# One sample at a time in the late part of the last chunk's interaction

## The diff under test

The late part makes one product for each sample, with slots 0 to 25 as the 26 weight columns, in the four strips in turn. Sample g of strip s is now sample 32 s + g of the chunk, where it was one of a pair. The copies out follow. The wait for the cleared pad slots goes from the late part.

```diff
-    assert BLOCKS * 2 * LATE_COLUMNS <= BANK
+    assert BLOCKS * LATE_COLUMNS <= BANK
...
             r0, r1 = tiles
             count = F - 1 if r1 == TILES else MOVED
-            found = wide[:, 0, 0:BLOCKS * 2 * LATE_COLUMNS].rearrange("p (g u n) -> p g u n", u=2, n=LATE_COLUMNS)
+            found = wide[:, 0, 0:BLOCKS * LATE_COLUMNS].rearrange("p (g n) -> p g n", n=LATE_COLUMNS)
             for s in strips:
-                b0 = s // 2 * 2 * BLOCKS + s % 2
                 for j in quadrants:
                     n = QUADS * (r0 - TILES + LATE_TILES) + j
-                    last = copy(pairs[QUAD * j:QUAD * j + count, LASTC, r0:r1, b0:b0 + 2 * BLOCKS - 1:2],
-                                found[QUAD * s:QUAD * s + count, :, s % 2, n:n + QUADS * (r1 - r0 - 1) + 1:QUADS]
+                    last = copy(pairs[QUAD * j:QUAD * j + count, LASTC, r0:r1, s * BLOCKS:(s + 1) * BLOCKS],
+                                found[QUAD * s:QUAD * s + count, :, n:n + QUADS * (r1 - r0 - 1) + 1:QUADS]
                                 .rearrange("p g r -> p r g"))
...
                 if part == 0:
-                    pe.wait_ge(s_padded, 2)
                     for e in range(2):
...
                 for g in range(part * (BLOCKS // 2), (part + 1) * (BLOCKS // 2)):
-                    for u in range(QUADS // 2):
-                        last = nc.tensor.matmul(wide[2 * QUAD * u:2 * QUAD * (u + 1), 0,
-                                                     g * 2 * LATE_COLUMNS:(g + 1) * 2 * LATE_COLUMNS],
-                                                two_samples(u, g, 0, QUAD).rearrange("d o t -> d (o t)"),
-                                                two_samples(u, g, LATE, F), start=True, stop=True)
+                    for s in range(QUADS):
+                        last = nc.tensor.matmul(wide[QUAD * s:QUAD * s + F - 1, 0, g * LATE_COLUMNS:(g + 1) * LATE_COLUMNS],
+                                                of_sample(LASTC, s, g, 0, F - 1),
+                                                of_sample(LASTC, s, g, LATE, F), start=True, stop=True)
```

## The program it belongs to

```python
e = jnp.stack([tbl_0[ids[:, 0]], ..., tbl_26[ids[:, 26]]], axis=1)   # 512 x 27 x 128, float32
z = einsum('bnd,bmd->bnm', e, e)[:, i, j]        # i, j = triu_indices(27, k=1)
h = jnp.concatenate([z.reshape(512, -1), dense_ctx], axis=1)         # 512 x 367
h = jnp.maximum(h @ W_top1 + b_top1, 0.0)        # 512
h = jnp.maximum(h @ W_top2 + b_top2, 0.0)        # 256
y = h @ W_top3                                   # 1
```

## The kernel as it stood

| | |
|---|---|
| time, median of 3 runs | 109.89 us (108.92 to 110.5) |
| the profiled execution: its own time, its span | 108.75 us, 106.9 us |
| TensorE matmul, weight load busy | 97.7 us (91%), 86.8 us (81%) |
| VectorE, ScalarE, GpSimd busy | 75.2 us, 55.4 us, 67.2 us |
| granted TensorE clock | 1.00 |
| chain that ended last, by engine | GpSimd 53%, TensorE 19%, issue 17%, DMA 5% |

### Profiler output for the unedited kernel

How to read it: one execution, slowest core, us unless ns; L and a number is a source line. 1 busy time by engine, 2 the same in 40 slices (tenths; PEclk the granted TensorE clock), 3 DMA queues, 4 the chain that set the end, 5 groups by cost and what they waited for, 6 DMA issues and landing times.

```text
span 106.9 us, 3699 instructions
## 1 busy us (share of the span) xinstructions
PE 97.7 (91%) x1554; PEld 86.8 (81%) x1554; DVE 75.2 (70%) x197; ACT 55.4 (52%) x154; POOL 67.2 (63%) x75
## 2 busy tenths in 40 slices
PE   3998999999999499999999889999993699999993
PEld 3865888888888399999889679899881699999991
DVE  2199999999997999953573696373169788281732
ACT  4143827957944930400973695331166997181731
POOL 2787777777777777777777777777777774000000
DMA  1999998966971279322222222222211322000000
GB/s 21 247 257 268 235 248 227 270 155 167 235 143 49 52 224 411 112 61 63 55 55 58 59 55 64 71 54 51 55 55 49 78 60 67 8 0 6 0 0 0
DMA packets 4872, 11.62 MB, mean 109 GB/s; under 512 B 2100, under 2 KB 2236, under 8 KB 4728
## 3 DMA queue, kind: packets, MB, share of 16 engines
q1 hardware_dynamic: 2680, 6.93, 23.5%
q0 software_dynamic: 2176, 4.46, 17.2%
HBM read 11.24 MB, written 0.00 MB: 105 GB/s over the span
## 4 chain that ended last, share of the span: by engine, by line
POOL 53%; PE 19%; issue 17%; DMA 5%; ACT 2%; POOLq 1%; DVE 0%
POOL rows L435 53%; PE acc L596 5%; PE wide L586 4%; PE acc L634 3%; DMA rows<-in_tbl_dram,idx 3%; ACT pairs L287 2%; DMA idx<-in_ids_dram 2%; PE wide L570 2%; PE tp L596 2%; POOLq L125 1%; PE tp L519 1%; PE acc L642 1%; PE tp L532 1%; ACT embT L275 0%; PE tp L570 0%
## 5 line engine op out<-in xcount | busy, mean ns | idle before, releaser
L435 POOL DMA_INDIRECT rows<-in_tbl_dram,idx x68 | 66.4, 977 | 21.8 <-issue 20.1
L459 PE MATMUL acc<-onehot,high 125*128 125x512 f32 x48 | 18.2, 399 | 0.6 <-ACT high L903 0.4
L459 PE MATMUL acc<-onehot,low 125*128 125x512 f32 x48 | 17.3, 390 | 0.0
L506 PE MATMUL acc<-onehot,high 125*128 125x256 f32 x64 | 16.7, 297 | 0.0
L747 DVE TENSOR_SCALAR onehot<-wanted,rownum 125x1024 fp32r<-125x1024 f32 x24 | 16.4, 750 | 0.0
L287 DVE COPY pairs<-wide 26x64 f32<-26x64 f32 (+2 forms) x52 | 11.0, 211 | 7.7 <-PE wide L551 4.6
L506 PE MATMUL acc<-onehot,low 125*128 125x256 f32 x64 | 15.7, 283 | 0.0
L903 ACT CAST high<-table 125x1024 fp32r<-125x1024 f32 x10 | 10.3, 1049 | 9.1 <-PE acc L459 7.2
L596 PE MATMUL acc<-pairs,w_sb 128*128 128x128 f32 x112 | 14.0, 278 | 0.4 <-ACT embT L922 0.4
L596 PEld LDWEIGHTS acc<-pairs,w_sb 128*128 128x128 f32 x112 | 13.0, 192 | 0.6 <-issue 0.5
L764 DVE TENSOR_TENSOR low<-table,high 125x512 fp32r<-125x512 f32 x20 | 12.6, 686 | 0.8 <-ACT high L903 0.8
(11 more groups left out here) (61 smaller groups left out, 110.0 us busy)
## 6 DMA issues: line engine op xcount, KB each, us to landing
table<-in_tbl_dram SPq DMA_DIRECT2D x10, 448.0 KB
rows<-in_tbl_dram,idx POOLq DMA_INDIRECT x68, 4.3
w_sb<-in_w_dram SPq DMA_DIRECT2D x1, 1024.0 KB, 4.6
table<-in_tbl_dram SPq DMA_DIRECT2D x10, 52.0 KB
w_sb<-in_w_dram SPq DMA_DIRECT2D x1, 512.0 KB, 5.9
pairs<-in_dense_dram SPq DMA_DIRECT2D x4, 8.0 KB
pairs<-stage SPq DMA_DIRECT2D x4, 8.0 KB
pairs<-stage SPq DMA_DIRECT2D x4, 10.5 KB
```

The costliest lines, as they stand in the source:

```text
L435: pool.indirect_dma_start(row(c, t), None, gathered[t - K], bass.IndirectOffsetOnAxis(ap=idx[:, c, t - K:t - K + 1].bitcast(U32), axis=0), ...
L459: return nc.tensor.matmul(acc[:, pick_bank(p, t), :], part[:, p % 2, t, k, :], onehot[:, (HOT[p] + k) % HOTBUFS, t, :], start=start, stop= ...
L506: last = nc.tensor.matmul(acc[:, pick_bank(p, t), cols], part[:, p % 2, t, k, :], onehot[:, (HOT[p] + k) % HOTBUFS, t, cols], start=(k == ...
```

## Forecast, written ahead of the run

TensorE was taken to bound the kernel's end after the last gather. 109.9 us less 0.6 gave 109.3 us, set to 109.2 us because the earlier profiled run was below its median; range 108.3 to 110.2 us.

## On the chip

The kernel now needs 1.2% more time.

| | before | after |
|---|---|---|
| time, median of 21 runs | 109.70 us | 111.19 us |
| profiled execution: own time, span | 108.75, 106.9 us | 110.10, 108.3 us |
| instruction records | 3,699 | 3,955 |
| granted TensorE clock, mean of the profiled run | 1.00 | 0.984 |
| late part of the interaction | 3.84 us | 4.57 us |

The ratio after to before is 1.0117, 95% interval 1.0079 to 1.0155: slower, by less than 2%. It leaves out each kernel's runs that are over 1.5% above its fastest; the medians of all 21 are 1.5 us apart.

What follows compares the result with a forecast made beforehand.

Steps and rivals of the forecast that it cites:

- TensorE alone sets the end from 93 us on: After the last gather, transposes from 93.07 us: the chain of waits holds only TensorE until the last small copy.
- the late part's length reaches the end one for one: Late interaction, 3.84 us before: a change of its length should reach the end fully; 0.2 to 0.8 us less.
- weight columns set the pace: Late interaction: 26 weight columns take 11.7 to 14.1 ns a record, for 30 ns with 64; total columns give 3.1 us.
- this pace could be multiplied by 256: Late interaction: 256 records at 11.7 ns are 3.0 us, at 14.1 ns 3.6 us, against 3.84 us.
- quick records outrunning their supply: Late interaction, rival: 1.5 us of issue idle on 3.0 us gives 4.5 us, ending at 110.5 us; no separate chance given.
- the copies out would not change: Copies out of the late interaction's bank: same number and size, new strides; nothing put down for them.

Runs made afterwards that it cites:

- second profile: The changed kernel run again unaltered, beside more runs of the kernel before: median 111.57 us of 6 runs against 109.35 us of 11, ratio 1.0184.

## Looking back

### Why the prediction was wrong

The forecast was 109.2 us, range 108.3 to 110.2 us, from a late part of the last chunk's interaction that would get 0.2 to 0.8 us shorter. The measured median was 111.19 us for 109.70 us, a ratio of 1.0117 with an interval of 1.0079 to 1.0155.

**The main cause.** The late part now has 256 matmul and 256 weight-load records, at 8.7 ns a pair. The program comes to TensorE in packets of about 256 records (the page counts 12 packets for TensorE's 3,108 records before, and 13 for 3,364 after). The profiled run of the changed kernel used the records up at 96.07 us, stood still for 2.07 us with "issue" as the only reason, and went on at 98.15 us, 2.3 us after the packet that began at 95.8 us. The pause more than eats the 1.35 us that the quicker records win (3.84 us less the 2.03 + 0.46 us of busy time): the late part took 4.57 us for 3.84, and 4.73 us in a second profile. With the first half alone done one sample at a time there was no pause and the late part took 3.15 us, though its packet began in the same 0.2 us of the run (95.4 to 95.6 us) as in the kernel with all products single; with 64 matmul records and their weight loads put in ahead of it in the changed kernel, the pause came exactly 64 matmul records earlier. Doing all products one at a time but leaving sample order, copies and the wait for the pad slots as they were brought the same pause, 2.08 us, so none of these three is needed for it.

The Trainium skill, Runtime: NRT & Kernel Launch, section "Instruction fetch mechanics", describes refills in 16 KiB blocks of 256 instructions, and calls the cost of a block border mostly hidden. The trace agrees with the block (0.21 MB in 13 packets). That the cost is mostly hidden held for the kernel before, where the one idle time of TensorE's matmuls put down to issue was 0.62 us, and not for the changed one, which paid 2.07 us at one border.

**The second part: the clock.** Behind the pause TensorE's granted clock was 0.50 (1.2 GHz for 2.4) for some 3.4 us, and the first 16 records of the last layer 1 took 3.29 us for 1.98. This happens in some runs and not in others; in the second profile of the changed kernel the clock stayed at 1.00 behind a pause of 2.36 us. That a pause is enough, without thin records (8 moving columns), was shown by a pause of 2.08 us put into the kernel before, with its old records: the clock fell to 0.50 as well, and the time rose to 114.80 us, ratio 1.0477. With half of the products thin and no pause, 12 runs had a mean clock of 0.984, for 0.983 in the kernel before beside them, so thin records without a pause showed no effect. Over 27 and 28 runs the mean granted clock was 0.976 for the changed kernel and 0.985 for the one before. At an equal mean clock of 0.984 the two were 1.0 us apart (110.70 and 109.68 us). So about 1 us of the loss is the pause, net of the gain. The rest goes with the lower clock: 0.5 of the 1.5 us between the first medians, and 1.2 of 2.2 us in the later series of 6 and 11 runs. This split is an estimate, as the mean clock does not tell where in a run the low stretch lies. The clock behind the pause cost the first 16 records of layer 1 1.3 us in the first profile and nothing in the second.

The Trainium skill, TensorE: Matmul & The Clock Gate, section "What's actually happening", says that the throttled state is the default and activity releases it; the 0.50 behind the inserted pause agrees.

**Point by point.**

- That TensorE alone sets the end from 93 us on, and that the late part's length reaches the end one for one: right, and true of the loss as well.
- That weight columns set the pace, so that records of 26 columns run at 11.7 to 14.1 ns for 30 ns: they were quicker, and more so than forecast, 8.7 ns up to the pause. In proportion to the weight columns it would be 30 x 26 / 64 = 12.2 ns. Moving columns went from 16 to 8 at the same time, and the strips used in turn from two to four; no run tells these apart.
- That this pace could be multiplied by 256: this is the step that failed. It was taken from stretches of 64 matmul records, with slower work between them, and it counted the 256 matmuls but not the 256 weight loads that come in the same packets. The pace of a short burst says nothing of how long it can be kept up; 512 records in a row are twice a packet. In its place the runs showed 2.49 us of work and a pause of 2.07 us, 4.57 us in all, where 3.0 to 3.6 us were forecast.
- The rival named, quick records outrunning their supply, was the right mechanism, at 110.5 us. It was priced from idle lines of the earlier interaction, at 1.5 us in all on top of 3.0; the pause measured was 2.07 us on top of 2.49. It left out the clock altogether. The range ended 1.0 us too low because this way was held unlikely.
- That the copies out would not change: right, 2.50 us on VectorE in both, and 2.38 us for 2.43 on ScalarE.

What stays open: when exactly the next packet is asked for; why the clock fell within the pause in one profile, 1.2 us behind it in another and not at all in a third; and why it stays down for 3.4 us in one run and 6.8 us in another. No run tells that.

### What to carry to other kernels

When a change splits work into more and quicker instructions, check the count as well as the pace: compare the records in a row with the records in one packet of the program (here 256, from the instruction queue's packets and the record count) and with the longest unbroken burst that the kernel already runs at that pace. Splitting only the pairs of the first 64 of the 128 samples kept the late part short (3.15 us for 3.84) with no pause, though the whole kernel's time didn't show it beyond its interval (0.992 to 1.0023). A pause of 2 us on TensorE is not priced at 2 us: the clock may fall behind it.

### What the runs showed of the hardware

- Products of one sample each in the four strips ran at 8.7 ns from one matmul record to the next (233 in 2.03 us), while each record by itself lasts 171 ns in the trace, so that many are under way together.
- After a program packet began, records went on 2.3 us later in the changed kernel (95.8 to 98.15 us) and 2.6 us later with the added records (99.14 to 101.78 us), though the packet's own transfer took about 0.9 us in the changed kernel (2.9% of 16 engines over 2 us).
- A pause of 2.08 us cost more than itself: 5.4 us in the median, with the clock at 0.50 for about 6.8 us of the profiled run.
